# Expert weights of layer 0 in portions between the rows of minus maxima

**Profiler page.** One profiled execution on the slowest core, in us unless ns is written; L12 is line 12 of the kernel. 1 busy time (PEld: TensorE's weight loads), 2 busy tenths in 40 slices (PEclk: granted clock), 3 DMA queues, 4 the chain that ended last, 5 costly groups with the idle time before them and its releaser, 6 DMA issues.

```text
span 567.5 us, 11368 instructions
## 1 busy us (share of the span) xinstructions
PE 469.4 (83%) x4080; PEld 322.9 (57%) x4080; DVE 356.8 (63%) x887; ACT 244.4 (43%) x459; POOL 201.6 (36%) x276
## 2 busy tenths in 40 slices
PE   3377499998999997799999999766788897789961
PEld 1254376565566663377776776444565665567540
DVE  3888356998998775135431338887877777741335
ACT  1052157375466655643353323225153553754212
POOL 2432030326486604005000047136435565520324
PEclk9778789998999998999999999988879888999985
DMA  8897400000210100233332253006100013000204
GB/s 275 269 388 217 99 1 3 5 2 3 75 59 23 39 4 3 56 113 102 103 107 72 74 186 102 2 1 241 57 2 11 11 49 104 3 3 1 72 25 147
DMA packets 28831, 44.11 MB, mean 78 GB/s; under 512 B 5729, under 2 KB 25057, under 8 KB 27489
## 3 DMA queue, kind: packets, MB, share of 16 engines
q1 hardware_dynamic: 26473, 37.09, 20.4%
q0 software_dynamic: 2304, 6.29, 3.5%
HBM read 28.13 MB, written 14.94 MB: 76 GB/s over the span
## 4 chain that ended last, share of the span: by engine, by line
PE 58%; DVE 25%; issue 5%; POOL 4%; DMA 4%; ACT 3%; SPq 0%; POOLq 0%; DVEq 0%; ACTq 0%
PE bank L933 8%; PE bank L955 6%; PE bank L739 6%; PE bank L828 5%; DVE work L1431 5%; PE bank L727 4%; PE bank L835 4%; PE bank L763 4%; PE bank L856 3%; DMA work<-work 3%; PE bank L759 3%; PE bank L878 3%; PE bank L787 3%; PE bank L784 2%; PE bank L940 2%
## 5 line engine op out<-in xcount | busy, mean ns | idle before, releaser
L1020 ACT ACTIVATE work<-bank 96x1024 bf16<-96x1024 bf16 (+5 forms) x187 | 107.7, 586 | 115.8 <-PE bank L739 49.7
L1431 DVE TENSOR_REDUCE work<-bank 128x4 f32<-128x512 f32 (+1 forms) x144 | 96.9, 686 | 47.7 <-PE bank L763 45.7
L1062 ACT ACTIVATE work<-bank 128x512 f32<-128x512 f32 x144 | 84.0, 596 | 77.9 <-PE bank L787 47.7
L739 PE MATMUL bank<-identb,work 128*96 128x128 bf16 x576 | 52.5, 248 | 23.7 <-DVE work L1359 7.8
L1188 POOL COPY work<-work 128x1024 bf16<-128x1024 bf16 (+1 forms) x16 | 19.5, 1218 | 123.8 <-DVE work L1415 123.8
L739 PEld LDWEIGHTS bank<-identb,work 128*96 128x96 bf16 x576 | 46.9, 146 | 28.3 <-issue 19.6
L727 PE MATMUL bank<-wqkv,xnT 128*128 128x512 f32 (+1 forms) x128 | 55.0, 562 | 3.4 <-ACT xnT L1020 1.5
L1738 DVE TENSOR_TENSOR work<-work,bank 128x176 f32<-128x176 f32 x47 | 15.8, 336 | 59.5 <-ACT work L1115 59.3
L759 PE MATMUL bank<-neg_ts,identb 128*128 128x512 bf16 (+1 forms) x144 | 48.3, 335 | 5.7 <-DVE work L1431 4.4
L835 PE MATMUL bank<-work,cst 128*32 128x256 f32 (+1 forms) x768 | 50.6, 333 | 0.0
L763 PE MATMUL bank<-work 96*128 96x256 bf16 (+1 forms) x320 | 49.0, 258 | 0.0
(11 more groups left out here) (204 smaller groups left out, 843.4 us busy)
## 6 DMA issues: line engine op xcount, KB each, us to landing
moe<-w_in SPq DMA_DIRECT2D x9, 1056.0 KB, 11.0
x_slots<-wo SPq DMA_DIRECT2D x41, 128.0 KB, 1.8
work<-x_slots SPq DMA_DIRECT2D x31, 128.0 KB, 2.2
y_slots<-work SPq DMA_DIRECT2D x31, 128.0 KB, 1.7
moe<-f1a_in SPq DMA_DIRECT2D x1, 2048.0 KB, 8.7
moe<-f1b_in SPq DMA_DIRECT2D x1, 2048.0 KB, 13.2
moe<-x_slots SPq DMA_DIRECT2D x1, 1280.0 KB, 6.2
work<-x_in SPq DMA_DIRECT2D x4, 256.0 KB, 5.8
```

The lines of the kernel that those rows point to most:

```text
L739: mm = nc.tensor.transpose(bfv(a.pj.bank(key))[0:STACK, u, :], stack[:, 8 * g + u].rearrange("p s d -> p (s d)"), identb[:, :])
L1020: return nc.scalar.activation(dst, src, ACT.Copy)
L1062: nc.scalar.activation(pT[at % 6], a.st.bank(w)[:, :], ACT.Exp, scale=SCALE)\
L1431: nc.vector.tensor_reduce(here[:, first:first + len(ms), half], a.s.bank((b, q))[:, :].rearrange("p (m s) -> p m s", s=n), AX_X, ALU.max, ...
```

**Timings so far.**

- time, median of 3 runs: 567.65 us (566.27 to 568.22)
- span of the profiled execution: 567.5 us
- mean granted clock of TensorE: 0.924 of full speed
- PE busy: 469.4 us, 83%
- DVE busy: 356.8 us, 63%
- ACT busy: 244.4 us, 43%
- POOL busy: 201.6 us, 36%
- moved by DMA: 44.11 MB, mean 78 GB/s

**Reference program.**

```
xn = layernorm(x)
x  = x + attention(xn) * silu(experts(xn))        # twice, with different branches
```

```
y += swiglu(t, w1[e], w3[e], w2[e]) * w_e[:, None]   # 16 experts
z  = swiglu(t, sw1, sw3, sw2)                        # shared
```

**Change tried.** The nine loads of expert weights stay the same DMAs of the same sizes, from the same queue and in the same order of each kind. Two of them (experts 0 to 5 of w13) stay where they were. The other seven move behind rows on SP's list: three behind rows 0 and 1, two behind row 2, two behind row 3.

```diff
-            for e in range(0, EXPERTS0, 3):
-                sp.dma_start(w13[:, e:e + 3], w13_d[:, e:e + 3]).then_inc(ld["w13"], 16)
-            for e in range(0, EXPERTS0, 6):
-                sp.dma_start(w2[0:FH, e:e + 6], w2_d[:, e:e + 6]).then_inc(ld["w2"], 16)
-
+            def up_weights(*experts):
+                for e in experts:
+                    sp.dma_start(w13[:, e:e + 3], w13_d[:, e:e + 3]).then_inc(ld["w13"], 16)
+
+            def down_weights(*experts):
+                for e in experts:
+                    sp.dma_start(w2[0:FH, e:e + 6], w2_d[:, e:e + 6]).then_inc(ld["w2"], 16)
+
+            up_weights(0, 3)
...
-            maximum_rows(attns[0], range(4))
+            maximum_rows(attns[0], range(2))
+            up_weights(6, 9, 12)
+            maximum_rows(attns[0], range(2, 3))
+            up_weights(15)
+            down_weights(0)
+            maximum_rows(attns[0], range(3, 4))
+            down_weights(6, 12)
             sp.wait_ge(norms[0].routed, 1)
```

**After the run.** The edit saved 1.6% of the run time.

The changed kernel takes 559.1 us (median of 4 runs, 557.51 to 561.81) where the kernel before takes 566.97 (median of 4). The ratio is 0.9843, with a 95% interval of 0.9813 to 0.9874: 8.9 us less, between 7.1 and 10.6. The two medians themselves lie 7.9 us apart. The forecast was 559.8 us, a ratio of 0.986, inside that interval. Timed twice more, the same kernel came to 0.9854 (0.9812 to 0.9896) and 0.9886 (0.9832 to 0.994). The profiled execution has a span of 560.0 us, 7.5 less than the one of before.

A forecast was written before the change was run, and what follows sets the result against it. PE's 7.05 us wait for row 0, queued behind the weight burst, was taken as the bound. Removing it gave 6.5 us, raised to 7.8 by the full clock; moved loads cost 0: 567.5 - 7.8 = 559.7, predicted 559.8 us, range 558.0 to 562.0.

The forecast's parts named there:

- Row 0 finds an empty queue and PE's wait goes: At L784, PE's first exp step: row 0 lands at 56.7 us, PE starts at 60.86, so the 7.05 us wait goes.
- What is late next: Behind the old wait, ACT's copy and DVE's reduction limit the start; the gain is 6.5 us, this term's lower bound.
- The full clock in place of the half: PE's steps from 60.86 us run at 2.4 GHz, not 1.2; the lead becomes 7.8 us, with bounds 6.5 and about 8.3.
- rival A: PE's steps from 60.86 us: wait goes but half clock stays; gain 6.5 us, time 561.1 us; chance 0.11.
- From there on the order, the lengths and the clock level are those of before: After DVE's third reduction behind the old wait, everything runs as before, so the lead of 7.8 us is carried.
- The gain is carried to the end: From 60.86 us to the end: each of four engines idled at least 6.5 us, so none holds the others back.
- The moved loads cost nothing: Seven loads behind rows 1 to 3 on SP's list fit the gaps before the next rows; cost 0.
- The cover of 10.3 us: At row 4, spare 5.6 us plus 4.7 us before PE needs it; beyond that each us costs PE one.
- B: After the old wait, another wait or more frequent clock falls eat the gain; half gone is 563.7 us; chance 0.06.
- C: At batch 2's first exp step, the last portion holds up row 4; time 569.3 us; chance 0.02.
- D: While portions fill the DMA engines, instruction blocks come late; three 1.5 us waits would give 564.4 us; chance 0.03.

**Why the prediction was right.**

- *Row 0 finds an empty queue and PE's wait goes.* Right: issued at 53.97, landed in 1.9 us, no wait at 60.56 (forecast 60.86). Row 0 was issued 0.75 us later than before; the lead was already -0.47 at 28 us, and the granted clock was 0.71 over 28 to 46 us for 0.82 before.
- *What is late next.* Right in its parts: the reduction on DVE frees the bank for max 1 at 62.95 (forecast 62.93), and ACT's part copy starts at 63.92 (forecast 63.71).
- *The full clock in place of the half.* Right in all three profiles of the changed kernel: here 1.00 up to 72 us, and the lead of 8.0 us at DVE's third reduction behind the old wait is what I forecast ("some 8 us ahead"). But it was no certain thing. In both runs with all nine loads behind a row, PE also reached this step with no wait for a DMA and its longest idle time shortly before was 1.24 us, and yet the clock fell to half at 63 us:

```profile
64.00:66.00 2.00, 2.00 (x13) 1.37 (x12) 0.69 (x1) 0.99 (x2) 0.00 (x0) 0.50 1.02 418
```

This line is of the run with all behind row 0; the other has 0.50 there too, with the DMA engines idle. The leads at 78 us were 6.2 and 6.4 us there, which is rival A. So for this term the forecast had some luck.
- *"From there on the order, the lengths and the clock level are those of before."* The clock level failed. The fall of the granted clock that the kernel before has over 82 to 86 us came over 72 to 80 us here, about twice as long, and took 1.5 us. Rows 1 to 4 therefore were 6.1 to 6.3 us earlier, not 7.8. In the changed kernel's other two profiles this fall is missing altogether, but row 0 was issued 2 us later than before, and the granted clock was at 0.50 over 54 to 60 us; the leads at 95 us are 7.3 and 7.2. The 1.5 us that came back later have a cause in the trace too: before, PE ran at half clock behind a wait of 2.1 us for row 7, and after the same wait it now runs at 1.00:

```profile
222.00:226.00 4.00, 3.42 (x32) 1.55 (x36) 0.89 (x4) 1.19 (x2) 1.18 (x2) 0.57 0.00 0
```

```profile
218.00:222.00 4.00, 3.70 (x65) 2.19 (x58) 0.65 (x4) 2.43 (x5) 0.00 (x0) 1.00 0.00 0
```

The first line is of the kernel before, the second of the changed one. That the experts start at 233.8 us, as forecast (233.6), is luck: 1.5 us were lost and 1.5 came back, and no step of the prediction has either.
- *The gain is carried to the end.* Right: all engines were idle at once, so all moved together, and the lead is constant to 0.3 us from 83 to 221 us. (the earlier trace rows shows the idle time of three engines; POOL had no work from 60 to 66 us in either trace.)
- *The moved loads cost nothing.* Right in the changed kernel: no DMA of the rows took over 3.1 us in the whole layer, and two loads moved or seven make no difference. The cover of 10.3 us that I reckoned for row 4 was not tested in itself, but with all nine loads there the same arithmetic gave a wait of 10 us and 15.2 were measured.
- *The rivals.* A did not hold at that place in the changed kernel, but it did in two of the experiments. Of B, "a clock that falls more often" came in part and was made good later. B's and D's waits: none that the kernel before lacks. C needs a far greater load at that place, and then it is real.
- Where I wrote of one queue I was right about the kernel, and too narrow about the cause: a second queue would not have helped against these packets.

**What to carry to other kernels.**

A small DMA that an engine waits for pays for all that is queued ahead of it, so look at what a burst stands in front of, not only at when the burst is needed. Cut the burst where the small DMAs have gone out and the next is far away, and reckon each portion against the gap with all that shares the DMA engines there; a portion too large at the wrong place costs more than the original burst did. When the small DMA has a queue of its own, look at how long the others' packets are: here it gained 0.3% among w2's and 1.5% among w13's.

**What the runs showed of the hardware.**

- A DMA of 88 partitions ran at a DMA share of 0.69, one of 80 and one of 8 in its place at 1.00, and the rate rose from 156 to 211 GB/s.
- With two queues in use, three DMAs of 8 KB landed in 8.3, 11.0 and 13.2 us among 12 KB packets of 0.85 us, and in 5.4, 5.8 and 6.8 us among w13's of 8.4 KB and 0.32 us. Without other traffic each took 1.9 us.
- The granted clock of PE fell to half over 72 to 80 us although PE had been busy for all of the 4 us before; what it worked on as the clock fell were the 32 products for the gate's logits. In the kernel before the clock also fell about 1 us behind them. But in the changed kernel's second profile the same products ran from 72 to 76 us with no fall, neither there nor right behind (the two lines below), and so in the third. These products alone don't bring it about, and why it falls stays open.

```profile
72.00:76.00 4.00, 4.00 (x38) 3.86 (x36) 0.87 (x2) 0.54 (x1) 2.62 (x5) 1.00 0.01 4
76.00:80.00 4.00, 4.00 (x60) 2.62 (x58) 3.19 (x10) 2.55 (x5) 0.00 (x0) 1.00 0.00 0
```
